# POOL starts a tile's gathers and scatters only after those of the preceding tile have landed

### Which function is being tuned?

```python
for i in range(3):                                   # gated layer
    m = h @ weight[i]
    agg = segment_sum(m[src], dst)
    h = gru_cell(agg, h, w_ih, w_hh, b_ih, b_hh)
x = layernorm(x + h)

agg = segment_sum(x[src], dst) / maximum(counts, 1)  # mean layer
out = layernorm(x + concatenate([x, agg]) @ weight)
```

### What does the change do?

Before a tile's gathers, POOL waits until the four gathers of the tile before have landed. In the part of the mean layer with scatters, it waits in the same way for the four scatters of the tile before. `SegmentSums.gather` serves all three gated layers and the mean layer.

```diff
@@ SegmentSums.gather
         wait(pool, self.summed, t.n - 3 if self.carries else t.n - 1)
         if self.carries:
             wait(pool, self.placed, t.n - 3)
+        if t.n > 0:
+            wait(pool, self.gathered[(t.n - 1) % 4], 64 * ((t.n - 1) // 4 + 1))
         pool.nop(nofuse=True)
         for j in range(J):
             self.nc.gpsimd.indirect_dma_start(
@@ mean_layer, POOL
                         wait(pool, y_done, t.n + 1)
+                        if t.m > 0:
+                            wait(pool, scattered[(t.n - 1) % 8], 64 * scatter_uses(t.n - 1))
                         pool.nop(nofuse=True)
                         for j in range(J):
                             nc.gpsimd.indirect_dma_start(
```

### Where does the old version spend its time?

One profiled execution on the slowest core, in us unless ns is written; L12 is line 12 of the kernel. 1 busy time (PEld: TensorE's weight loads), 2 busy tenths in 40 slices (PEclk: granted clock), 3 DMA queues, 4 the chain that ended last, 5 costly groups with the idle time before them and its releaser, 6 DMA issues. The chain is left out here.

```text
span 5858.1 us, 75481 instructions
## 1 busy us (share of the span) xinstructions
PE 4203.1 (72%) x16190; PEld 2481.9 (42%) x16190; DVE 3953.5 (67%) x13620; ACT 2911.7 (50%) x6388; POOL 3489.5 (60%) x3136
## 2 busy tenths in 40 slices
PE   5676659999994565466664779967996679756654
PEld 3333335555552333244443445534443334356543
DVE  6566759999995444377774775567666888746533
ACT  0566638787881001166663445534443455546543
POOL 4676658888876888555555650056005648855455
PEclk8788869999997777688886999989998999868876
DMA  6232323333323333466664774467445657657521
GB/s 219 69 87 80 78 73 110 114 110 114 110 90 74 62 63 62 63 189 192 194 196 132 207 208 134 125 195 218 149 141 163 179 163 214 187 186 225 174 78 53
DMA packets 785244, 802.40 MB, mean 137 GB/s; under 512 B 138081, under 2 KB 551849, under 8 KB 784667
## 3 DMA queue, kind: packets, MB, share of 16 engines
q1 hardware_dynamic: 403802, 393.43, 22.9%
q0 software_dynamic: 117504, 209.42, 14.7%
q10 hardware_dynamic: 263488, 194.72, 10.1%
HBM read 445.32 MB, written 351.92 MB: 136 GB/s over the span
## 5 line engine op out<-in xcount | busy, mean ns | idle before, releaser
L463 PE MATMUL gate_bank<-gate_ht,gate_whh 128*128 128x512 f32 x1764 | 902.1, 627 | 57.3 <-DVE gate_n L533 33.8
L927 POOL DMA_INDIRECT xh<-mean_xh,mean_pos_all x392 | 377.3, 962 | 346.3 <-issue 140.7
L463 PEld LDWEIGHTS gate_bank<-gate_ht,gate_whh 128*128 128x128 f32 x1764 | 332.9, 201 | 472.8 <-issue 375.2
L2064 PE MATMUL back_ps_sums<-back_same,back_rows 128*128 128x512 f32 x400 | 287.9, 886 | 288.6 <-DMA back_rows<-x_a,back_idx 288.6
L1447 POOL DMA_INDIRECT ffn_rows<-att_sums,ffn_idx x392 | 394.3, 1006 | 124.3 <-issue 108.2
L290 POOL DMA_INDIRECT gate_rows<-h_a,by_pos x200 | 195.8, 979 | 430.4 <-POOLq L118 326.0
L459 PE MATMUL gate_bank<-by_rank,gate_win 128*128 128x512 f32 x882 | 436.5, 594 | 0.6 <-DVE by_rank L344 0.4
L1492 PE MATMUL ffn_ps_u<-ffn_xs_t,ffn_up_w 128*128 128x512 f32 x784 | 386.7, 595 | 1.1 <-issue 1.1
L1499 PE MATMUL ffn_ps_f<-ffn_hg,ffn_f 128*128 128x512 f32 x784 | 386.4, 595 | 1.4 <-ACT ffn_hg L1682 1.4
L2045 POOL DMA_INDIRECT back<-back_out,back_dest x200 | 324.5, 1623 | 68.7 <-issue 61.0
L322 PE MATMUL gate_bank<-gate_hot,gate_rows 128*128 128x128 f32 x1200 | 184.4, 301 | 242.5 <-issue 165.8
(11 more groups left out here) (270 smaller groups left out, 11875.2 us busy)
## 6 DMA issues: line engine op xcount, KB each, us to landing
mean_x<-x_a SPq DMA_DIRECT2D x196, 256.0 KB
back<-blank ACTq DMA_DIRECT2D x99, 264.0 KB, 4.4
mean_rows<-back SPq DMA_DIRECT2D x98, 264.0 KB
hp<-mean_xh SPq DMA_DIRECT2D x98, 264.0 KB
gate_x<-xh SPq DMA_DIRECT2D x98, 264.0 KB
gate_hot<-hot_rows SPq DMA_DIRECT2D x100, 256.0 KB
ffn_x<-in_x_in SPq DMA_DIRECT2D x98, 256.0 KB
ffn_xr<-in_x_in SPq DMA_DIRECT2D x98, 256.0 KB
```

What stands on the lines that cost most here:

```text
L463: last = nc.tensor.matmul(bank_[:, :], whh[:, c * D:(c + 1) * D], ht[:, t.slot4, :], start=not inputs, stop=True)
L927: nc.gpsimd.indirect_dma_start(out=g["xh"][:, :], out_offset=bass.IndirectOffsetOnAxis(ap=pos_all[:, t.n, j:j + 1], axis=0), in_=xh[:, t.n ...
L2064: last = nc.tensor.matmul(ps_sums[t.slot][:, :], rows[:, t.slot4, j, :], same[:, t.slot, j, :], start=j == 0, stop=j == J - 1)
```

### What were the times without the change?

| | |
|---|---|
| time, median of 3 | 5875.26 us (5874.65 to 5877.12) |
| the profiled execution's own time | 5859.95 us |
| its span | 5858.1 us |
| busy: PE, DVE, ACT, POOL | 72%, 67%, 50%, 60% |
| scatters of the last stage (L716), 196 | first at 5525.6 us, last at 5845.7 us |
| DMA share, 3180 to 3497 us (edge part, first gated layer) | 0.72 |
| DMA share, 3817 to 4123 us (second) | 0.69 |
| DMA share, 4415 to 4770 us (third) | 0.60 |
| DMA share, 5140 to 5495 us (mean layer) | 0.68 |
| DMA share, 5495 to 5858 us (the end) | 0.25 |

### What happened to the run time?

New time over old: 1.0321, so slower.

| | before | after |
|---|---|---|
| time, median of 8 runs each | 5872.19 us (5853.93 to 5877.37) | 6057.44 us (6039.26 to 6073.77) |
| ratio | | 1.0321, 95% interval 1.0302 to 1.0339 |
| span of the profiled execution | 5858.1 us | 6045.1 us |

The kernel became 3.2% slower. From the page of the kernel after: the span, the busy tenths of POOL and the granted clock in 40 slices, and two groups with their idle time.

What follows compares the result with a forecast made beforehand. POOL was taken to pace the changed stages, with a floor of 7.05 us a tile; losses of 40, 53, 5 to 10 twice, 22 and perhaps 20 us made about +150 us, so 6025 us, range 5930 to 6130 us.

Steps and rivals of the forecast that it cites:

- a floor under each tile: Gather and scatter stages: a tile needs 4.7 us of issues, a landing and a restart, 6.65 to 7.3 us.
- the first two gated layers: Gathers of these stages: the first loses 0.8 us x 50 = 40 us, the second 1.05 x 50 = 53.
- The round 20 us added for irregular waits: Changed stages: waits that no longer overlap other irregular waits add perhaps 20 us.
- the restart: POOL at each tile border: starting again after the landing takes about 0.3 us.
- the issues: POOL in each tile: four gathers of 0.94 us with 0.30 us between take 4.7 us.
- a landing under traffic: End of a tile's last gather to PE's sums: the landing takes 1.65 to 2.3 us.
- The estimate of 7.05 us a tile: Changed stages: the estimated floor of a tile, within a range of 6.65 to 7.3 us.
- Slack in a stage's average: Changed stages: the traced mean pace of a tile leaves 1 to 2 us of slack above POOL's issues.
- comparing means: Scatters: floor set against the traced mean of 6.6 us a tile, a loss of 0.45 x 49 = 22 us.
- The third layer and the mean layer: Third gated layer and edge part of the mean layer: already near 7 us a tile, they lose 5 to 10 us each.
- the normalisation: POOL's work in the third gated layer: falls inside the wait for the landing and costs nothing more.
- The way to the other side: Changed stages: transfers collide less, rows land sooner, the loop fits the old pace, 5860 us; faster had chance 0.04.

### Why the prediction came true, and which of its terms were off

**The main cause.** The change makes POOL wait, once a tile, for the round trip of the last indirect DMA, where before it went on after 0.30 us or waited for something else. After the change no gap between two tiles of gathers is under 2.18 us, and none between two tiles of scatters under 2.01 us, in 244 borders; before, 161 of the 244 were under these floors. The time rose by 3.2%, 6057.44 against 5872.19 us. The floor is the round trip of a single DMA: with every gather waiting for the one before, so that one alone is under way, no gap between gathers was under 2.17 us. Moving the same wait ahead of the fourth gather, behind three issues of 1.25 us, gave the time back entirely: ratio 0.9999 (0.9983 to 1.0016). The Trainium skill states in DMA: Bandwidth & Descriptors, section Anatomy of one DMA — SWDGE (gpsimd) path, a fixed cost of about 2.0 us, most of it completion; the trace agrees in size, with 2.2 us from a single scatter's start to its landing. The Trainium skill says in the section Rules for kernel authors of the same page to issue a DMA early and wait on its semaphore late; the time with the wait ahead of the fourth gather agrees.

**The forecast.** It said 6025 us, between 5930 and 6130, and slower with a chance of 0.91. The time is 6057. The mechanism, a floor under each tile of 4.7 us of issues, a landing and a restart, was the right one, and so was the forecast that the first two gated layers pay most, since they had the shortest tiles (6.3 and 6.0 us against 7.0 and 6.9). The size is nearer than the terms deserve: the forecast was 150 us more and 185 were measured, but in the profiled executions the five stages together grew by 207 us where their own terms gave some 130. The round 20 us added for irregular waits, and 20 us that the stretches between the stages gave back, closed half of that distance of 77 us; the second is luck.

**The mis-sized term: the restart.** The prediction took 0.3 us, the time between two issues with no wait. POOL in fact starts 0.59 us after PE has begun the sums that the same landing releases, in all 49 borders of the second layer and 48 of 49 of the mean layer, and 0.60 us after it in all 49 of the third. So the best border costs 1.6 us + 0.6 us = 2.2 us, where the prediction had 1.65 + 0.3 = 1.95 us. In the first layer it is 0.69 us in 32 of the 46 borders that can be read.

**The mis-sized terms: the issues, and a landing under traffic.** The estimate of 7.05 us a tile held for the scatters (7.0) alone. The second layer came to 7.7 us: 4.95 us of issues on average in place of 4.7, and a mean gap of 2.77 us in place of 2.35. It lost 83 us where 53 were forecast, the first 67 where 40 were. The 4.7 us go by the median issue of 0.94 us, but some issues take 1.1 to 1.5 us; in the trace before, the average from a tile's first start to its last end was already 4.85 us in the second layer and 5.03 in the first. In the gap, the restart makes up 0.3 us and a later landing 0.1 us of the 0.4 that were missing. What lengthens a landing is in part other traffic: in the second layer the 21 borders with a store of node rows issued in the last 1.25 us before the fourth gather ended had gaps of 3.18 us on average, the 28 others 2.46 us. With these stores left out, the borders at the same point of the work had 2.56 us and the others 2.54. With the loads of the one-hot matrices left out and the stores kept, it was 2.72 and 2.48 us. What makes up the other 0.3 us above the floor stays open, and so does the excess of the mean layer, where leaving out the one-hot loads brought nothing.

**Slack in a stage's average.** The prediction compared the floor with the mean time of a tile. Lifting every short gap of the trace before to the floor, and leaving the long ones, gives 54, 54, 13, 25 and 53 us for the five stages; measured were 67, 83, 20, 18 and 20. For the scatters comparing means (22 us forecast) was the better way. There short gaps of 0.5 us alternated with waits of 5.3 us for a finished tile, with eight buffers between: what POOL loses at the short borders it takes off the next long wait. The wait of the scatters alone cost 0.5%, some 29 us on a time of 5898, not the 53. In the second gated layer such a buffer does not help, since POOL is itself what the sums come to wait for: PE started them behind a gather's landing in 44 of 49 borders. That this is why it lost more than the lifted gaps give was not tested.

**The third layer and the mean layer.** Forecast were 5 to 10 us each, measured 20 and 18. Where the normalisation stands behind the gathers, in 42 of the third layer's 49 gaps, it does run inside the round trip, as forecast: it takes 1.0 to 1.6 us of a gap whose median is 2.28 us. The forecast 20 us for irregular waits and the 20 us that the stretches between the stages gave back are of the same size; the latter was not foreseen and is not explained.

**The way to the other side** was that transfers collide less and land sooner. The DMA share in the second layer did fall, from 0.69 to 0.54, but a gather alone on its queue still needed 2.17 us at least, in a kernel where every gather waits for the one before and the share is near 0.3; its median was 2.38 us in the second layer, against 2.55 after the change. So there was little to win back, and the fall of the share is mostly the same transfers spread over more time.

### What carries over to other kernels?

A wait for a DMA's landing costs its issuing engine a whole round trip when it stands right behind the issue, and nothing when enough issues stand between: the same wait cost 3.2% ahead of a tile's first gather or scatter and 0.0% ahead of the fourth. To size such a wait, take the time from an issue's end to the start of the first consumer, and add how much later the waiting engine starts behind the same landing (0.59 us for POOL behind PE here), not the time between two of its issues. Whether a stage's idle time absorbs it is read from the gaps one by one and from the buffers between, not from the share of busy time.

### What did the runs show of the hardware?

- A scatter of 128 rows of 512 bytes landed 2.2 us after its start in the median (4.5 at most) in the kernel where every scatter waits for the one before, and POOL started the next 0.8 us after that: with 0.96 us of issue the pitch of such a chain is 2.99 us. The Trainium skill's page DMA: Bandwidth & Descriptors, section Anatomy of one DMA — SWDGE (gpsimd) path, calls HBM the heaviest target for the completion. Here scatters into HBM had a floor of 2.01 us behind the issue and gathers into SBUF one of 2.17 us; the gathers read at random from HBM, though, and ran beside more traffic, so the two are not the same test.
- POOL's next gather started 0.59 to 0.61 us after PE's first matmul behind the same landing, in 146 of the 147 borders of the second and third gated layer and the mean layer; between two issues with no wait it was 0.30 us.
- In the second gated layer the gaps with a 256 KB store issued from ACT in the last 1.25 us before the fourth gather ended were 3.18 us on average, the others 2.46 us; with the stores left out, 2.56 and 2.54 us at the same places.
- PE's granted clock fell with its waits, from 0.90 to 0.81 in the second gated layer, and PE's busy time there rose from 221 to 247 us for the same 856 matmuls. Eight of them took 2.05 us behind 4.10 us of idle time, at a granted clock of 0.50, and 1.13 us behind 0.57 us of idle time, at a granted clock of 1.00: the clock's two levels, 1.2 and 2.4 GHz. It cost the tiles of that layer nothing, since POOL followed the landing by the same 0.59 us at all 49 borders, at either clock.
